# Float32r halves of queries and keys for a self-attention, with score and maximum products on two groups of PE rows

## The diff under test

Queries and keys are kept as two float32r parts in place of three bf16 parts; the projection makes the second part with one subtraction on DVE. Each stack holds three products of parts (48 rows) twice, at row 0 and at row 64, each 16 rows with a DMA of its own: 12 loads for a slot where there were 6. The score product reads rows 0 to 49, the maximum product rows 64 to 111. In a step PE now issues score half 0, maximum half 0, the product of the step before with the values, score half 1, maximum half 1. The rows of ones come by one DMA instead of a memset; two later buffers are allocated after the attention.

```diff
--- before.py
+++ after.py
@@ -54,6 +54,8 @@
 MAXROW = PROD + 1
 KROWS = PROD + 3
 ONES = float(np.uint32(0x3F803F80).view(np.float32))
+PAIRED = 3 * DH
+UPPER = 64
 VW = 32
 RSQRT_MAGIC = float(0x5F3759DF)
 ROUND = 12582912.0
@@ -189,6 +191,16 @@
         dve.tensor_tensor(p3, f, p2, ALU.subtract).then_inc(split, 1)
 
 
+def halve_store(sp, jobs, parts, split, stored):
+
+    for j, job in enumerate(jobs):
+        sp.wait_ge(split, j + 1)
+        for a, b, dst in job.stores:
+            sp.dma_start(dst, parts[:, j % NB, :, a:b].bitcast(F32)).then_inc(stored[j % NB], 16)
+    for r in range(NB):
+        sp.wait_ge(stored[r], 16 * sum(len(j.stores) for j in jobs[r::NB]))
+
+
 def split_store(sp, jobs, parts, split, stored):
 
     for j, job in enumerate(jobs):
@@ -199,6 +211,30 @@
         sp.wait_ge(stored[r], 16 * sum(len(j.stores) for j in jobs[r::NB]))
 
 
+def halve_read(act, jobs, ps, full, parts, made, read, split, stored, first=0, last=None):
+
+    for j, job in list(enumerate(jobs))[first:last]:
+        act.wait_ge(made, j + 1)
+        if j >= NB:
+            act.wait_ge(split, j - NB + 1)
+            act.wait_ge(stored[j % NB], 16 * len(job.stores) * (j // NB))
+        c = job.cols
+        for out in (full[:, j % NB, 0:c], parts[:, j % NB, 0, 0:c]):
+            act.activation(out, ps[:, j % NB, 0:c], ACT.Identity, bias=job.bias if job.bias is not None else 0.0,
+                           scale=job.scale).then_inc(read, 1)
+        act.wait_ge(read, 3 * j + 2)
+        act.sem_inc(read, 1)
+
+
+def halve_rest(dve, jobs, full, parts, read, split):
+
+    for j, job in enumerate(jobs):
+        c = job.cols
+        dve.wait_ge(read, 3 * j + 3)
+        dve.tensor_tensor(parts[:, j % NB, 1, 0:c], full[:, j % NB, 0:c], parts[:, j % NB, 0, 0:c].bitcast(F32),
+                          ALU.subtract).then_inc(split, 1)
+
+
 def parts_view(dram, b, blk, a, n):
 
     return dram[:, b, blk * P:(blk + 1) * P, a:a + n].rearrange("t p c -> p t c")
@@ -210,13 +246,13 @@
         sem, sb, psum = makers(nc, st, "ps")
         resT = sb("resT", [96, TOK], F32)
         full = sb("split_full", [P, NB, CH], F32)
-        parts = sb("split_parts", [P, NB, 3, CH], BF16)
+        parts = sb("split_parts", [P, NB, 2, CH], F32R)
         tmp = sb("cos_tmp", [96, 2, D], F32)
         ps = psum("ps_split", [P, NB, CH], F32)
         ps_res = psum("ps_res", [P, 2, CH], F32)
         ps_v = psum("ps_v", [P, 2, CH], F32)
         res_made, res_read, w_made, w_step, cos_done = sem("res_made"), sem("res_read"), sem("w_made"), sem("w_step"), sem("cos")
-        made, read, rest, split = sem("made"), sem("read"), sem("rest"), sem("split")
+        made, read, split = sem("made"), sem("read"), sem("split")
         stored = [sem(f"stored{r}") for r in range(NB)]
         v_made, v_read = sem("v_made"), sem("v_read")
         jobs = []
@@ -272,7 +308,7 @@
             link(dve.tensor_tensor(G.holo[0:HARM, 0, 1, :], G.holo[0:HARM, 0, 1, :], G.holo[0:HARM, 1, 1, :], ALU.mult))
             dve.tensor_tensor(G.holo[0:96, 0, 0, :], G.holo[0:96, 0, 0, :], G.holo[0:96, 1, 0, :],
                               ALU.mult).then_inc(w_made, 1)
-            split_rest(dve, jobs, full, parts, read, rest, split)
+            halve_rest(dve, jobs, full, parts, read, split)
 
         @block.scalar
         def _(act):
...
@@ -439,6 +475,15 @@
         sp.dma_start(stack[row:row + rows], one.broadcast_to([rows // DH, DH, one.shape[-1]])).then_inc(ready, 16)
 
 
+def load_halves(sp, n, stack, dram, order, ready):
+
+    src = dram.rearrange("t b (h d) c -> t (b h) d c", d=DH)
+    for base in (0, UPPER):
+        for place, part in enumerate(order):
+            row = base + place * DH
+            sp.dma_start(stack[row:row + DH].bitcast(F32), src[part, n.times(1)]).then_inc(ready, 16)
+
+
 def load_batch_keys(sp, b, stack, dram, ready):
 
     src = dram.rearrange("t b (h d) c -> t b d h c", d=DH)
@@ -451,17 +496,19 @@
 
     NKT = S // P
     EB = 4
-    ROWS = PROD + 2
+    ROWS = PAIRED + 2
+    STACK_LOADS = 12
     HALF = NKT // 2
     STEP_O, STEP_M = 2, 4
     with ExitStack() as st:
         sem, sb, psum = makers(nc, st, tag)
-        q_stack = sb("q_stack", [P, 4, S], BF16)
-        k_stack = sb("k_stack", [P, 4, S], BF16)
+        q_stack = sb("q_stack", [P, 4, S], F32R)
+        k_stack = sb("k_stack", [P, 4, S], F32R)
+        ones = sb("ones", [2, 2 * P], F32R)
         values = sb("values", [P, 4, NKT, VW], F32)
         probs = sb("probs", [P, EB, S], F32)
         neg_max = sb("neg_max", [P, 4, TPB], F32)
-        max_rows = sb("max_rows", [TPB, 4, 2, P], BF16)
+        max_rows = sb("max_rows", [TPB, 4, 2, P], F32R)
         out_raw = sb("out_raw", [P, 2, 2 * P], F32)
         inv_sum = sb("inv_sum", [P, 2, 2, 4], F32)
         pm = psum("ps_max", [P, 2, 2 * CH], F32)
@@ -470,7 +517,7 @@
         pmisc = psum("ps_misc", [P, CH], F32)
         ready = [sem(f"stack{r}") for r in range(4)]
         rows_in = [sem(f"rows{r}") for r in range(4)]
-        const, rows_set = sem("const"), sem("rows_set")
+        const, ones_set, rows_set = sem("const"), sem("ones_set"), sem("rows_set")
         max_made, max_done = sem("max_made"), sem("max_done")
         misc_made, misc_done = sem("misc_made"), sem("misc_done")
         row_hi, row_done = sem("row_hi"), sem("row_done")
@@ -499,8 +546,8 @@
                 r = n.ring()
                 sp.wait_ge(row_done, n.times(1, 1))
                 for part in range(2):
-                    sp.dma_start(q_stack[PROD + part:PROD + part + 1, r, :],
-                                 max_rows[:, r, part, :]).then_inc(rows_in[r], 16)
+                    sp.dma_start(q_stack[PAIRED + part:PAIRED + part + 1, r, :].bitcast(F32),
+                                 max_rows[:, r, part, :].bitcast(F32)).then_inc(rows_in[r], 16)
 
             def slot(s):
                 if s.c + 1 < SLOTS or not s.known():
@@ -511,18 +558,23 @@
 
             def load(n):
                 r = n.ring()
-                load_queries(sp, n, q_stack[:, r, :], G.q_dram, ready[r])
-                load_keys(sp, n, k_stack[:, r, :], G.k_dram, ready[r])
-
-            for n in range(4):
+                load_halves(sp, n, q_stack[:, r, :], G.q_dram, (0, 0, 1), ready[r])
+                load_halves(sp, n, k_stack[:, r, :], G.k_dram, (0, 1, 0), ready[r])
+
+            load(Slot(0, 0))
+            load(Slot(0, 1))
+            sp.wait_ge(ones_set, 1)
+            sp.dma_start(k_stack[PAIRED:PAIRED + 2].rearrange("p r (g c) -> p (r g) c", c=2 * P).bitcast(F32),
+                         ones[:].rearrange("p (o c) -> p o c", o=1).bitcast(F32).broadcast_to([2, 16, 2 * P])).then_inc(rows_set, 16)
+            for n in range(2, 4):
                 load(Slot(0, n))
-            sp.wait_ge(rows_set, 1)
             rows(Slot(0, 0))
             run_slots(sp, 0, SLOTS - 1, 0, SLOTS - 5, slot)
 
         @block.gpsimd
         def _(pool):
             link = linker(pool, const)
+            pool.memset(ones[:].bitcast(F32), 1.0).then_inc(ones_set, 1)
             link(pool.memset(values[:], 0.0))
             link(pool.memset(values[:, :, :, DH:DH + 1], 1.0))
 
@@ -538,12 +590,17 @@
 
                 r = n.ring()
                 if m == 0:
-                    pe.wait_ge(ready[r], n.turn(32 * LOADS, 32 * LOADS))
+                    pe.wait_ge(ready[r], n.turn(16 * STACK_LOADS, 16 * STACK_LOADS))
                 wait(pe, max_done, pos(n, (NKT, m - 1)))
                 for h in range(2):
-                    mm = pe.matmul(pm[:, m % 2, h * CH:(h + 1) * CH], q_stack[0:PROD, r, m * P:(m + 1) * P],
-                                   k_stack[0:PROD, r, h * CH:(h + 1) * CH], start=True, stop=True)
+                    mm = max_half(n, m, h)
                 mm.then_inc(max_made, 1)
+
+            def max_half(n, m, h):
+
+                r, rows = n.ring(), slice(UPPER, UPPER + PAIRED)
+                return pe.matmul(pm[:, m % 2, h * CH:(h + 1) * CH], q_stack[rows, r, m * P:(m + 1) * P],
+                                 k_stack[rows, r, h * CH:(h + 1) * CH], start=True, stop=True)
 
             def max_turn(n, index):
 
@@ -582,31 +639,41 @@
                     mm = pe.transpose(pmisc[:, h * P:(h + 1) * P], out_raw[:, s.ring(2), h * P:(h + 1) * P], G.ident[:])
                 mm.then_inc(misc_made, 1)
 
-            def ahead(s, t):
-                if ahead_of(s, t):
-                    max_unit(*ahead_of(s, t))
+            def ahead(s, t, h):
+
+                if not ahead_of(s, t):
+                    return
+                n, m = ahead_of(s, t)
+                if h == 0:
+                    if m == 0:
+                        pe.wait_ge(ready[n.ring()], n.turn(16 * STACK_LOADS, 16 * STACK_LOADS))
+                    wait(pe, max_done, pos(n, (NKT, m - 1)))
+                mm = max_half(n, m, h)
+                if h == 1:
+                    mm.then_inc(max_made, 1)
 
             def slot(s):
```

(23 more changed lines are left out.)

## The computation

```python
def _L0_attn_ref(x, basis_q, phase_q, amp_q, ...):
    def holo_linear(x, basis, phase, amp):
        resonance = jnp.einsum('bli,hi->blh', x, basis)
        w = amp * jnp.cos(phase)
        return jnp.einsum('blh,oh->blo', resonance, w)
    scale = head_dim ** (-0.5)
    q = split_heads(holo_linear(x, basis_q, phase_q, amp_q))
    k = split_heads(holo_linear(x, basis_k, phase_k, amp_k))
    v = split_heads(holo_linear(x, basis_v, phase_v, amp_v))
    attn = jnp.einsum('bhqd,bhkd->bhqk', q, k) * scale
    attn = jax.nn.softmax(attn, axis=-1)
    out = jnp.einsum('bhqk,bhkd->bhqd', attn, v)
    return holo_linear(out, basis_o, phase_o, amp_o)
```

## The kernel as it stood

| what | value |
|---|---|
| median of three runs | 1653.92 us |
| span of the profiled execution | 1649.7 us |
| PE, DVE, ACT busy over the span | 81%, 64%, 53% |
| 120 to 200 us (attention): PE, DVE, ACT busy | 80.00, 66.30, 56.68 of 80 us |
| 280 to 350 us (attention): PE, DVE, ACT busy | 70.00, 57.87, 49.44 of 70 us |
| granted clock in both | 1.00 |
| 640 to 680 us (a later attention): PE busy, granted clock | 29.08 of 40 us, 0.99 |
| loads of the stacks for the first four slots, issued by SyncE | 65.08 us to about 81.1 us |
| first exponential of the attention | 92.74 us |

### Profiler output for the unedited kernel

How to read it: one execution, slowest core, us unless ns; L and a number is a source line. 1 busy time by engine, 2 the same in 40 slices (tenths; PEclk the granted TensorE clock), 3 DMA queues, 4 the chain that set the end, 5 groups by cost and what they waited for, 6 DMA issues and landing times. The chain is left out here.

```text
span 1649.7 us, 25567 instructions
## 1 busy us (share of the span) xinstructions
PE 1338.3 (81%) x7901; PEld 758.5 (46%) x7901; DVE 1063.1 (64%) x2109; ACT 876.5 (53%) x1483; POOL 209.5 (13%) x353
## 2 busy tenths in 40 slices
PE   5689999999996557779989999979515668874885
PEld 1223333333334223558878888864214323343663
DVE  5578888888865457653347575745989557744547
ACT  3346777777775246566566767635612336543232
POOL 0000000000000011010020202004651010022400
PEclk9579999999998779979999999989857769996887
DMA  8301000100000421113234444400000331104001
GB/s 297 114 20 37 31 29 29 35 32 29 30 10 1 127 72 66 39 65 102 72 120 141 140 140 140 140 27 1 0 0 1 96 80 53 47 14 151 1 0 64
DMA packets 72151, 106.92 MB, mean 65 GB/s; under 512 B 19337, under 2 KB 45322, under 8 KB 71570
## 3 DMA queue, kind: packets, MB, share of 16 engines
q1 hardware_dynamic: 71698, 105.03, 19.7%
q0 software_dynamic: 384, 1.05, 0.2%
HBM read 87.53 MB, written 18.25 MB: 64 GB/s over the span
## 5 line engine op out<-in xcount | busy, mean ns | idle before, releaser
L641 DVE TENSOR_REDUCE a_neg_max<-a_ps_max 128x1 f32<-128x1024 f32 x256 | 310.2, 1223 | 73.0 <-PE a_ps_max L544 63.3
L623 ACT ACTIVATE a_probs<-a_ps_score 128x512 f32<-128x512 f32 x512 | 277.8, 594 | 144.1 <-PE a_ps_score L562 143.7
L1545 PE MATMUL f_ps_h<-f_h_hi,f_w_hi 128*128 128x512 f32 x640 | 252.3, 394 | 8.3 <-DVE f_w_lo L1536 4.4
L1545 PE MATMUL f_ps_h<-f_h_lo,f_w_hi 128*128 128x512 f32 x640 | 250.6, 392 | 0.0
L544 PE MATMUL a_ps_max<-a_k_stack,a_q_stack 96*128 96x512 bf16 x512 | 159.4, 394 | 11.2 <-DMA a_k_stack<-k_parts 9.4
L573 PE MATMUL a_ps_out<-a_probs,a_values 128*32 128x256 f32 x2048 | 164.3, 393 | 0.4 <-ACT a_probs L623 0.4
L562 PE MATMUL a_ps_score<-a_q_stack,a_k_stack 98*128 98x512 bf16 x512 | 156.6, 385 | 4.3 <-DMA a_q_stack<-a_max_rows 4.1
L1536 DVE TENSOR_TENSOR f_w_lo<-w_raw,f_w_hi 128x1024 fp32r<-128x1024 f32 (+1 forms) x96 | 111.7, 1166 | 51.3 <-ACT f_w_hi L1531 51.2
L1545 PEld LDWEIGHTS f_ps_h<-f_h_hi,f_w_hi 128*128 128x128 f32 x640 | 121.2, 189 | 37.8 <-DVE f_w_lo L1536 4.8
L1545 PEld LDWEIGHTS f_ps_h<-f_h_lo,f_w_hi 128*128 128x128 f32 x640 | 121.3, 190 | 24.7
L1752 DVE TENSOR_TENSOR f_h_lo<-f_h_full,f_h_hi 128x512 fp32r<-128x512 f32 x64 | 44.2, 691 | 88.4 <-ACT f_h_hi L1668 87.8
(11 more groups left out here) (337 smaller groups left out, 2226.8 us busy)
## 6 DMA issues: line engine op xcount, KB each, us to landing
w_raw<-in_ffn_units SPq DMA_DIRECT2D x80, 512.0 KB, 3.3
qx_parts<-p_split_parts SPq DMA_DIRECT2D x32, 192.0 KB, 2.3
w_raw<-in_ffn_w SPq DMA_DIRECT2D x16, 256.0 KB, 2.6
wmat<-in_wmat SPq DMA_DIRECT2D x1, 3584.0 KB, 15.0
q_parts<-ps_split_parts SPq DMA_DIRECT2D x8, 384.0 KB
k_parts<-ps_split_parts SPq DMA_DIRECT2D x8, 384.0 KB, 2.7
a_q_stack<-q_parts SPq DMA_DIRECT2D x32, 96.0 KB
a_k_stack<-k_parts SPq DMA_DIRECT2D x32, 96.0 KB
```

What stands on the lines that cost most here:

```text
L623: act.activation(probs[:, e, h * CH:(h + 1) * CH], pscore[:, h, :], ACT.Exp).then_inc(exp_done, 1)
L641: dve.tensor_reduce(neg_max[:, n.ring(), m:m + 1], pm[:, m % 2, :], AX_X, ALU.max, negate=True).then_inc(max_done, 1)
L1545: mm = pe.matmul(out, w[:, slot, wcols], x, start=(first and n == 0), stop=(last and n == len(pairs) - 1))
```

## Timing with the edit

Run time went up by 16.5%.

The kernel after the change takes 1927.4 us (median of four runs, 1922.64 to 1932.46) against 1653.6 us: a ratio of 1.1653, 95% interval 1.1622 to 1.1685. The profiled execution has a span of 1920.9 us against 1649.7 us.

A forecast was written before the change was run, and what follows sets the result against it. The prediction took the attention to be bound by a chain through PE and ACT closed by the new order: 44 us for it, plus 7 for loads, minus 6 for the projection, 45 us more, about 1698 us, range 1655 to 1735 us.

The forecast's parts named there:

- the chain of the new order: Attention on PE: values product waits for the exponential, score half 1 behind it; 1.71 us a step, 44 us over 32 slots.
- the granted clock may fall; the wide upper side holds that: Attention on PE: the clock, 1.00 with PE full, may fall as PE waits more; no size, left to the range.
- SyncE's 48 loads come 7 us later: Start of the attention: 48 loads instead of 24 at about 0.65 us each, first row transfer 7 us later.
- the two terms of the start: Before the attention's first steps: SyncE's loads 7 us later, and the projection an estimated 6 us less.
- the projection saves 6 us: Projection: two DVE operations a job fewer, but stores of 8 bytes for 6; an estimated 6 us less.
- the overlap makes DVE the pace, about 1615 us: Attention: overlap shortens the chain below DVE's work, about 11.3 us a slot, time near 1615 us; faster given 0.14.

## Review

### Why the prediction was wrong: the clock fell for the whole attention, and it stood in the range instead of in the sum

**The main cause.** Of the 274 us lost, the larger part is TensorE's clock: granted 1.00 (2.4 GHz) in the attention before, 0.50 (1.2 GHz) after. With four full-height products added to each step of the changed kernel, in PE's wait, the clock was 1.00 and the time 1751.9 us in place of 1927.4 us: at least 175 us are the clock's, as the added work is in that time. The other 98 us, at most, are the new order with float32r at full clock, and an estimated 25 us of them are the added products themselves.

**Why the clock fell.** Two things came together in the changed kernel: products that use fewer rows of the array, and a wait. A wait in the same place didn't do it alone: with the new order put into the bf16 kernel of 96 and 98 rows, PE was busy 343 of 360 us (326 in the changed kernel), and the clock stayed 1.00. (a) Each product now has 48 or 50 rows in place of 96 or 98. With maximum and score put on the same rows, one after the other, PE had no gap in 360 us and the clock stayed 0.50; with the same float32r products given 96 and 98 rows it rose within about 15 us of the first exponential (88.93 us), and the time fell from 2056.9 to 1720.6 us. The kernel with 96 and 98 rows waits too (PE busy 349 of 360 us) and kept 1.00. So rows matter, and float32r isn't what holds the clock down. (b) Overlapped on two row groups the two products use 98 rows together, but for half the time, and then PE waits. With the wait taken away (the product with the values behind both pairs) the clock rose at 128 us and the time was 1629.2 us. So the wait matters as well, when the products have 48 and 50 rows. The Trainium skill, "TensorE: Matmul & The Clock Gate", part 1 (What's actually happening), says that the default state is throttled and that activity releases it. The traces agree on the default: the clock was 0.50 at the start of the attention in all seven kernels. In one run activity did not release it: with score and maximum one after the other on rows 0 to 49, PE was busy 360 of 360 us, and the clock stayed 0.50. What exactly the chip counts isn't settled here.

**The step "the chain of the new order": right, and it carries less than the loss.** The prediction had score half 1 behind the product with the values, which waits for the exponential of the score before: 1.71 us a step, 14.07 us a slot, 44 us in all. The new order alone, in the bf16 kernel, gave 1.64 us a step and 13.77 us a slot (226.68 to 240.45 us between the transfers of maxima), and 1693.2 against 1652.4 us: 41 us, 35 us of it in the slots. With bf16 at full clock the term was well sized. With float32r it was too small: the exponential starts 0.53 us after the start of the score instead of 0.42 us with bf16, where the prediction had taken 0.50 us. The float32r kernel with 96 and 98 rows, at full clock in the same order, takes 14.7 us a slot and 1720.6 us, 69 us more than before.

**The step "the granted clock may fall; the wide upper side holds that": this is what failed.** It was given no price and no place in the sum of 45 us. The kernel before had a price in its own first step, which ran at 0.50: from the product with the values to the next product 1.02 us (95.62 to 96.64 us) in place of 0.57 us. In the changed kernel every PE term of the chain grew in this way. The product with the values takes 1.01 in place of 0.57 us, from the start of a score to its exponential it is 0.83 in place of 0.50 us (242.12 to 242.95 us in the timeline of the changed kernel), the exponential about 0.60 us, and back to PE about 0.06 us: 2.50 us a step, measured 2.49 us. A slot took 21.25 us, which over 32 slots is the loss of 274 us. Such a case, near 1930 us, belonged in the forecast with a chance of its own, since the change put a wait into a stretch that had none. That the rows of the products matter too stood in no row of the kernel before. The range to 1735 us held only the case of full clock.

**The step "SyncE's 48 loads come 7 us later": far too large.** The 48 loads and the one of the rows of ones were issued from 60.53 to 85.44 us, about 0.5 us each and not 0.65 us. The first row of maxima was ready at 84.66 us and its transfer was issued at 85.49 us, so the loads held it up by about 0.8 us. The first exponential came at 89.28 us against 92.74 us before, 3.5 us earlier, where the two terms of the start had it 1 us later. At 0.65 us the estimate had the cost of loads of 16 to 48 rows for loads of 16.

**The step "the projection saves 6 us": about right.** The first load was issued at 60.53 us against 65.08 us, 4.6 us earlier.

**The rival "the overlap makes DVE the pace, about 1615 us": not in this order.** The overlap itself worked (starts 0.01 us apart or less). In the other order, with both pairs in front of the product with the values, the kernel took 1629.2 us in one run, with DVE busy 289.4 of 320 us and a slot of 11.49 us (225.66 to 237.15 us) where the rival had 11.3 us. The Trainium skill, "TensorEngine Tiling (Array Packing)", section PSUM Bottleneck, says that packing speeds up TensorE but not the emptying of PSUM; the trace agrees: the reduction of the maxima took 1222 ns, as it did before, and DVE's busy share rose from 83% to 90%.

**Open.** No run has the changed order with overlapped pairs at full clock and without added products, so the split of 175 and 98 us is a bound and not a measurement of each. Nor was it tried whether the changed kernel, which starts its attention at 0.50, would keep 1.00 once it had it. All runs but the one with the order alone are single runs; the differences that the argument uses are 175 to 336 us.

### What to carry to other kernels

When a change makes products use fewer rows of the array, and above all when it opens a wait beside them in a stretch where PE was full, work out the step at both levels of the clock and ask which one the kernel would settle in: here the lower level lasted from the first step to the last. With 96 and 98 rows a wait in the same place left the clock at 1.00. A product that waits for another engine should not stand in PE's order ahead of the product that feeds that engine; the pairs in front and the waiting product behind gave 1629.2 us, the waiting product between them 1927.4 us, with the same instructions, though most of that difference, at least 175 us, is the clock. A busy share of 100% is no proof of a full clock: read the granted clock beside it.

### What the runs showed of the hardware that was not expected

- PE busy for 360 of 360 us, with 48- and 50-row products one after the other and the product with the values, of 128 rows and 32 columns, in each step, at a granted clock of 0.50 throughout.
- Two float32r products of 48 and 50 rows at row 64 and row 0, into different banks, overlapped almost entirely: both started at 232.29 us and took 0.62 us each.
- The rise of the clock came late: 38 us after the first exponential with overlapped pairs and no wait, about 15 us after it with 96 and 98 rows, while PE had no gap from 95 us to the rise in either.
- Added work made a kernel faster: four more products a step, 1751.9 us in place of 1927.4 us.
